# Last layer of a fused network: the third tile's choice moved to the front of VectorE's body, the probability computed in two parts

## The diff under test

VectorE's body begins with the third tile's choice and the second half's `rest` (taken from the end of the body before). The probability is cut: its first three operations (`exponentials`) come after the second tile's pick, and its last two one body later than before. ScalarE marks the third tile before its first `unit`, and makes the tanh between the two units. TensorE's `down` waits for single halves of the high and low parts, third by third, and no longer for both low halves at once. Two more bodies are written out ahead of the loop.

```diff
-        RUN = (-1, NG + 1, 3, NG - 2)
+        RUN = (-1, NG + 1, 5, NG - 2)
...
                 def down(g, q, t, edge, third):
-                    if third == 0:
-                        if t == 0:
-                            pe.wait_ge(low, (g + 1) * HC)
-                        if at_least(edge, 0, 1):
-                            pe.wait_ge(picked, g * NT + t - 2)
+                    if t == 0:
+                        if third == 0:
+                            pe.wait_ge(high, g * HC + 1)
+                        if third == 1:
+                            pe.wait_ge(high, g * HC + 2)
+                        if third:
+                            pe.wait_ge(low, g * HC + third)
+                    if third == 0 and at_least(edge, 0, 1):
+                        pe.wait_ge(picked, g * NT + t - 2)
...  (ScalarE's body)
+                    if mid:
+                        mark_below(g - 1, 2, before)
                     if ahead:
                         unit(g, 0, edge)
                     if mid:
-                        mark_below(g - 1, 2, before)
+                        act.wait_ge(less_ready, g)
+                        if at_least(edge, 1, 1):
+                            act.wait_ge(share_step, (g - 2) * SHARE + 1)
+                        nc.scalar.activation(warp[:, :], less[1 - q][:, :], ACT.Tanh, scale=0.5).then_inc(warped, 1)
                     if ahead:
                         unit(g, 1, edge)
...
                     if main:
                         copy_marks(g, 0, edge)
-                    if mid:
-                        act.wait_ge(less_ready, g)
-                        if at_least(edge, 1, 1):
-                            act.wait_ge(share_step, (g - 2) * SHARE + 1)
-                        nc.scalar.activation(warp[:, :], less[1 - q][:, :], ACT.Tanh, scale=0.5).then_inc(warped, 1)
-                    if main:
                         mark_below(g, 1, edge)
                         copy_marks(g, 1, edge)
...  (VectorE)
-                def probability(g, q, edge):
+                def exponentials(g, edge):
                     dve.wait_ge(warped, g + 1)
+                    if at_least(edge, 0, 1):
+                        dve.wait_ge(share_step, g * SHARE)
                     (tensor_scalar, reciprocal, tensor_reduce as before)
+
+                def probability(g, q, edge):
                     dve.wait_ge(share_step, g * SHARE + 3)
                     (tensor_scalar, reciprocal as before)
...  (VectorE's body)
                     if mid:
                         choose(g - 1, 2, before)
+                    if main:
+                        rest(g, q, 1)
+                    if within(edge, 2):
+                        probability(g - 2, q, None if edge is None else edge - 2)
+                    if mid:
                         pick(g - 1, 1 - q, 1, before)
+                        exponentials(g - 1, before)
                     if edge == 0:
                         dve.wait_ge(marks_cleared, 3 * NT)
                     if main:
                         choose(g, 0, edge)
+                    if ahead:
+                        rest(g + 1, 1 - q, 0)
                     if mid:
                         pick(g - 1, 1 - q, 2, before)
-                    if ahead:
-                        rest(g + 1, 1 - q, 0)
                     if main:
                         choose(g, 1, edge)
-                    if ahead:
-                        rest(g + 1, 1 - q, 1)
-                    if main:
                         pick(g, q, 0, edge)
-                    if mid:
-                        probability(g - 1, 1 - q, before)
```

## The program it belongs to

```python
H = gelu(xf @ W1 + b1)                          # 64 -> 256
probs = softmax(H @ Wg + bg)                    # 8 experts
assign = argmax(probs)
for e in range(8):
    y = H @ Wd[e] + bd[e]                       # 256 -> 64
    out = out + where(assign == e, probs[:, e:e + 1] * y, 0.0)
h = h + out
```

## Baseline

| what | value |
|---|---|
| median of 3 runs | 990.75 us (990.15 to 990.94) |
| the profiled execution | 990.84 us, span 989.0 us |
| TensorE matmul busy, whole span | 817.9 us (83%) |
| VectorE busy, whole span | 639.7 us (65%) |
| from 800 to 900 us of the span: TensorE / VectorE / ScalarE busy | 96.87 / 77.92 / 54.38 us |
| granted TensorE clock from 800 to 900 us | 1.00 of full speed |
| one `choose` on VectorE | three operations of 0.17, 0.16 and 0.17 us |
| the probability's five operations | 0.17, 0.30, 0.18, 0.17 and 0.18 us |
| one `rest` / one `pick` on VectorE | 0.55 / 0.69 us |

### Profiler output for the unedited kernel

One profiled execution on the slowest core, in us unless ns is written; L12 is line 12 of the kernel. 1 busy time (PEld: TensorE's weight loads), 2 busy tenths in 40 slices (PEclk: granted clock), 3 DMA queues, 4 the chain that ended last, 5 costly groups with the idle time before them and its releaser, 6 DMA issues. The chain is left out here.

```text
span 989.0 us, 19714 instructions
## 1 busy us (share of the span) xinstructions
PE 817.9 (83%) x5464; PEld 588.1 (59%) x5464; DVE 639.7 (65%) x1476; ACT 445.8 (45%) x997; POOL 232.4 (24%) x333
## 2 busy tenths in 40 slices
PE   5992164662299999966999999999996999999996
PEld 5651163552277777742454454454444999999996
DVE  0128878996557777762555555555554777777776
ACT  0003403441155555533556556556554555555553
POOL 4105905761002222220111111111111121121222
PEclk9997575555599999986999999999998999999998
DMA  9637101121001111112222222222220011111111
GB/s 165 126 85 146 24 1 49 80 89 40 34 9 46 45 44 43 44 45 72 65 73 62 57 72 63 56 72 63 56 58 18 18 28 28 32 24 32 32 24 32
DMA packets 108962, 53.18 MB, mean 54 GB/s; under 512 B 90145, under 2 KB 105397, under 8 KB 108934
## 3 DMA queue, kind: packets, MB, share of 16 engines
q1 hardware_dynamic: 101332, 50.70, 20.9%
q10 hardware_dynamic: 7090, 2.11, 1.3%
q0 software_dynamic: 512, 0.02, 0.0%
HBM read 30.99 MB, written 15.52 MB: 47 GB/s over the span
## 5 line engine op out<-in xcount | busy, mean ns | idle before, releaser
L108 POOL TENSOR_TENSOR ln_variance<-ln_power,norm_consts 96x4 f32<-96x4 f32 (+2 forms) x88 | 26.2, 298 | 499.4 <-DVE ln_power L102 499.4
L111 POOL TENSOR_TENSOR ln_rstd<-ln_variance,norm_consts 96x4 f32<-96x4 f32 (+2 forms) x88 | 127.9, 1454 | 6.9
L1166 ACT ACTIVATE attn<-at_scores 96x768 f32<-96x768 f32 x128 | 96.4, 802 | 38.2 <-PE at_scores L1090 38.2
L919 ACT ACTIVATE hidden<-ex_up,up_bias 128x384 f32<-128x384 f32 x128 | 73.9, 579 | 74.3 <-PE ex_up L878 56.6
L1090 PE MATMUL at_scores<-xm,x_scored 64*96 64x384 f32 x512 | 99.5, 507 | 3.6 <-issue 3.0
L1204 DVE COPY xm<-at_xm 128x384 f32<-128x384 f32 x64 | 35.7, 557 | 102.0 <-PE at_xm L1076 102.0
L952 DVE TENSOR_TENSOR gated<-hidden,ex_gate 128x384 f32<-128x384 f32 x128 | 70.1, 552 | 42.2 <-ACT hidden L919 20.9
L1097 PE MATMUL at_ax<-attn,x_tokens 96*64 96x384 f32 x512 | 95.3, 493 | 0.0
L1208 DVE COPY attn_x<-at_ax 128x384 f32<-128x384 f32 x128 | 70.7, 555 | 34.6 <-PE at_ax L1097 31.2
L1372 PE MATMUL la_y<-down_low,hidden_high 128*128 128x256 f32 (+1 forms) x384 | 83.0, 298 | 0.0
L1372 PE MATMUL la_y<-down_high,hidden_high 128*128 128x256 f32 (+1 forms) x384 | 77.9, 285 | 0.4 <-DVE hidden_low L1492 0.3
(11 more groups left out here) (160 smaller groups left out, 1659.2 us busy)
## 6 DMA issues: line engine op xcount, KB each, us to landing
xs<-ln_stack SPq DMA_DIRECT2D x16, 384.0 KB, 2.6
x_projected<-xt_dram SPq DMA_DIRECT2D x64, 96.0 KB, 2.4
x_scored<-xt_dram SPq DMA_DIRECT2D x64, 96.0 KB, 2.4
image<-in_x SPq DMA_DIRECT2D x8, 441.0 KB
xn_dram<-ln_out SPq DMA_DIRECT2D x32, 96.0 KB, 1.7
xt_dram<-ln_turned SPq DMA_DIRECT2D x64, 48.0 KB, 2.0
x_tokens<-xn_dram SPq DMA_DIRECT2D x32, 96.0 KB, 2.1
h_dram<-h SPq DMA_DIRECT2D x32, 96.0 KB, 2.0
```

Of the source, the lines that this page charges most:

```text
L111: nc.gpsimd.tensor_tensor(L.rstd[q][:, :], L.variance[q][:, :], consts[0][:, 0:L.nb], ALU.pow).then_inc(L.rstd_ready, 1)
L919: nc.scalar.activation(cols(hidden, c), ps_up[c % 2][:, 0:GT], ACT.Gelu, bias=P["up_bias"][:, c:c + 1]).then_inc(activated, 1)
L1166: nc.scalar.activation(attn[b][:, :].rearrange("p (s n) -> p s n", s=2), ps_s[b % 2][0:T, :].rearrange("p (s n) -> p s n", s=2)[:, :, 0:CH ...
```

## On the chip

The kernel needs nearly the same time, 0.38% more.

The changed kernel takes 994.30 us (median of 6 runs, 992.77 to 995.07), the kernel before 990.45 us beside it; the ratio is 1.0038 (95% interval 1.0025 to 1.0051): slower by 0.4%, where 985.0 us was forecast.

The account below looks back on a forecast made before the run. TensorE was taken to bound the last layer. From 990.75 us, 11 came off for the third tile's turn, 6 came back at the first tile's, 0.5 came off at the end: 985.0 us, range 980.5 to 989.5.

Parts of the forecast that it names:

- TensorE's list as the bound: Last layer: TensorE's matmul pairs follow every 0.24 us, and a body ends when TensorE has gone through its list.
- what the third tile's turn would give back: TensorE's wait at the turn of the third tile's marks goes whole: 0.37 us x about 30 bodies = 11 us.
- The cause it gave, the probability ahead of the choice: VectorE: the third tile's choice begins only at 852.92, after the probability's five operations; it could start over 1 us sooner.
- The second half's `rest`: The remaining half, awaited in thirds, costs nothing: it is ready about 1 us early.
- a new wait of 0.2 us a body: First tile's turn: its choice, behind the exponentials, comes about 0.2 us late; 6 us come back.
- the exponentials down at about 0.7 us: VectorE: the exponentials, about 0.7 us with their gaps, now stand ahead of the first tile's choice.
- 0.5 us to the end of the kernel: At the end, some 0.5 us is won, where the exponentials precede the last pick.
- The prediction's way to the other side: First tile's choice 0.45 us late in every body, VectorE becomes the bound, time ends at 993; slower was given 0.09.

## Looking back

### Why the prediction was wrong

**The main cause.** The kernel became slower because the change made TensorE wait longer than before, at other places. It took away 10.8 us of waits at the third tile's turn (the matmul of `turn_marks`, which needs that tile's choice) and put 16.3 us of others in their place (10.4 at the first tile's turn, 5.9 at the third tile's `down`), counted over the 175 us from 790 to 965 us. The new ones come from the list that VectorE now has between the third tile's choice and that tile's `pick`. Two parts of them made the kernel slower than before: the `pick` queued behind a `rest`, which TensorE's `down` waits for (all of the 5.9 us), and the first operation of the exponentials, which in about half the bodies stands still until GpSimd's residual addition ends. With the `pick` put back ahead of the `rest` alone the kernel took 987.91 us, with the addition made to wait alone 988.99 us, with both 983.48 us, against 994.30 us as changed.

**What held.** The prediction gave TensorE's list as the bound and 11 us as what the third tile's turn would give back. Over 790 to 965 us it had been 10.8 us, and after the change that turn follows the pair of matmuls before it by 0.24 us: whole, as forecast. The cause it gave, the probability ahead of the choice, is only a part: in the first bodies of the kernel before, written out with the same order, that turn waited for nothing. The second half's `rest`, which `down` now awaits only before its later thirds, costs nothing, as forecast: no listed wait is for it. The prediction also gave the first tile's turn a new wait of 0.2 us a body, 6 us in all, because the exponentials stand ahead of that tile's choice. With both other losses taken out (the `pick` put back ahead of the `rest`, the addition made to wait), 6.1 us stay there in that stretch, so the step was sized rightly for exponentials that nothing holds. That this kernel's 983.48 us is only 1.5 us from the 985.0 us forecast is in part luck: from the third group's up projection to the last it took 193.0 us in place of 196.7, 3.7 us less where 5 were forecast, and another 3.9 us came at the start and the end of the layer, where 0.5 was forecast.

**The term that was mis-sized.** The prediction put the exponentials down at about 0.7 us, from rows where the first of them takes 0.17 us. In the place where the change puts it, it meets GpSimd's addition, which lasts 0.60 us: it takes 0.51 to 0.53 us in about half of the bodies, the first tile's turn then stands 0.82 us behind its pair and not 0.47, and the body lasts 7.22 and not 6.86 us. That is 5.3 us of the time, by the medians of the changed kernel and of the one in which the addition waits. A duration read where another engine was idle did not carry over to where it is busy; the order of issue on GpSimd was not looked at.

The Trainium skill, on the page "SBUF — State Buffer", section "Who interferes with whom", says that VectorE and GpSimd share one pair of SBUF ports, that a `tensor_scalar` may take it, that whichever issues first has it for its whole instruction, and that the other is blocked and not slowed. The trace agrees: the held operation ends 0.04 us after the addition (863.62 and 863.58), and where it begins 0.07 us before the addition (856.24 and 856.31) it takes 0.17 us.

**The wait that was missed.** The prediction followed VectorE's list only to the choices. It passed over that `down` of the third tile also waits for the `pick` of that tile one group earlier, and that the diff put a `rest` of 0.55 us ahead of this `pick`. In the sum this stood at nothing. The tile's first pair of matmuls starts about 0.2 us late in the loop's bodies (0.42 us after the pair before it in place of 0.24); putting the `pick` back shortened the loop's bodies by 0.21 us and the kernel by 6.4 us.

**The side terms.** The prediction gave 0.5 us to the end of the kernel and nothing to the start. From the last up projection to the issue of the last store the time fell from 19.8 to 18.0 us, and from the first to the start of the third group's from 10.5 to 9.0 us, with the granted clock over 760 to 770 us at 0.72 and not 0.61. With the two written-out bodies put back into the loop the start took 9.0 us too, so it was not these; beyond that no run takes the two apart from the rest of the change. They are why the kernel lost only 3.9 us, though its bodies in between (from 770 us to the last up projection) took 203.4 us in place of 196.7. (In the traces, the last layer also begins 0.9 us later after the change, behind layers that it does not touch.)

**The rivals.** The prediction's way to the other side, the first tile's choice 0.45 us late in every body and 993 us, came near the measured time, but not by what happened. The first tile's turn is 0.23 us late in one body and 0.58 in the next, about 0.4 on average; a further 0.2 us a body is lost at the `pick`, which that rival didn't have, and VectorE is not the bound, since it stands waiting for TensorE's matmuls itself, 23.5 us from 790 to 965 us.

The wait for single halves and the two bodies more that are written out are not the cause either: both are in the kernel that took 983.48 us. With those two bodies put back into the loop the time even rose to 999.64 us, since the operation that meets the addition was then held in all of the loop's bodies; why it was is open.

### What to carry to other kernels

When operations move in one engine's list, walk that list for every semaphore it gives, not only for the one that the move is for: an operation put ahead of a release delays it, and here 0.55 us put ahead of one cost TensorE 0.2 us a body. And ask what an engine that can block this one runs at the new place; where the two start nearly together, as here, order them with a wait, or the cost is left to chance. A group's min, median and max show such a thing where its mean hides it.

### What the runs showed of the hardware

A VectorE operation of 0.17 us took 0.50 to 0.62 us where it began 0.02 to 0.13 us after the start of GpSimd's 0.60 us addition, and ended 0.02 to 0.04 us after it; where it began 0.05 to 0.08 us before the addition it took 0.17 us. The reciprocal (0.30 us) was not held: at 856.44 to 856.74 it ran inside the addition of 856.31 to 856.91. GpSimd is held as well: its subtraction of the largest logit took 0.23 us in the kernel before and 0.44 to 0.50 us in the loop after the change, where it begins during a `rest` of VectorE (861.37 to 861.93; the subtraction 861.51 to 862.01). No listed wait of TensorE ends on that one.

The kernel's first bodies, written out, took 6.23 to 6.26 us before the change, and the third tile's turn waited for nothing in them, while those of the loop took 6.66 to 7.07 us. It is the same with the `pick` first and the addition waiting: 6.29 to 6.38 us and no late turn where the bodies are written out, 6.60 and 6.71 us in the loop. Part of it shows in the kernel before: in one of the loop's two bodies VectorE stands still for 0.40 us before its first operation, for nothing that the profile shows. What it costs to write out more bodies, or all, was not tried.
